# A GRU recurrence: one scan over interleaved pairs for r * n + x, and the candidate's input products made step by step

### Which function is being tuned?

```python
gx = jnp.einsum('blc,gc->blg', x, wih) + bih
def step(hprev, gxt):
    gh = hprev @ whh.T + bhh
    r = jax.nn.sigmoid(gxt[:, :h] + gh[:, :h])
    z = jax.nn.sigmoid(gxt[:, h:2 * h] + gh[:, h:2 * h])
    n = jnp.tanh(gxt[:, 2 * h:] + r * gh[:, 2 * h:])
    hn = (1.0 - z) * n + z * hprev
    return (hn, hn)
...
y = jax.nn.silu(fwd + bwd) * jax.nn.silu(z)
y = jnp.einsum('bld,cd->blc', y, w_out).reshape(B, H, W, C)
return x + y
```

### Which lines change?

The tile of r gets two places per element: 0 in the first (set once at the start), r in the second. The recurrent part of the candidate's pre-activation (`g == 2`) and its input part are written side by side into one PSUM tile, in two buffers by the step's parity. One `tensor_tensor_scan` over the 128 interleaved elements computes `state = data0 * state + data1`: the zero resets it to the recurrent part, and r times that plus the input part is the second result. The tanh reads every second element. The input's products for the candidate are made one step ahead, in 16-column pieces; the ones for r and z stay in 128-column pieces, now in steps 3 to 6 of a half. The four input splits of a half follow its first two steps, two at a time, and the z products of the gate go into two steps instead of three.

```diff
--- before.py
+++ after.py
@@ -47,12 +47,13 @@
 NI = N // WIN
 C = DK * B
 GC = TW * B
-INPUTS = (1, 2, 2, 2, 3, 2, 0, 0)
-SPLITS = (3, 5, 6, 7)
+INPUTS = (0, 0, 0, 2, 2, 2, 2, 0)
+SPLITS = (0, 1)
+FIRST_INPUTS = 3


 AT_HSUM, AT_HSIG, AT_HSILU, AT_ZSIG, AT_ZSILU, AT_GATED, AT_Y = 1, 2, (2, 3), 4, (4, 5), 6, 7
-AT_GATE_Z = (1, 2, 3)
+AT_GATE_Z = (1, 2)
 KS = 6
 EARLY_SLOTS = 3
 UP, DOWN = float(2 ** KS), float(2 ** -KS)
@@ -745,10 +746,9 @@
         x_hi = [[sb(f"x_hi{r}{f}", [D1, TW, B], F16) for f in range(2)] for r in range(2)]
         x_lo = [[sb(f"x_lo{r}{f}", [D1, TW, B], F16) for f in range(2)] for r in range(2)]

-        r = [sb(f"r{c}", [D, C]) for c in range(CH)]
+        r = [sb(f"r{c}", [D, C, 2]) for c in range(CH)]
         z = [sb(f"z{c}", [D, C]) for c in range(CH)]
         zc = [sb(f"zc{c}", [D, C]) for c in range(CH)]
-        t1 = [sb(f"t1{c}", [D, C]) for c in range(CH)]
         cand = [sb(f"cand{c}", [D, C]) for c in range(CH)]
         new = [sb(f"new{c}", [D, C]) for c in range(CH)]
         kept = [sb(f"kept{c}", [D, C]) for c in range(CH)]
@@ -780,15 +780,14 @@


         ps_rz = [[psum(f"ps_rz{c}{f}", [P, 2, DK, TW, B]) for f in range(2)] for c in range(CH)]
-        ps_nx = [[psum(f"ps_nx{c}{f}", [P, DK, TW, B]) for f in range(2)] for c in range(CH)]
-        ps_ns = [psum(f"ps_ns{c}", [P, BANK // B, B]) for c in range(CH)]
+        ps_n = [[psum(f"ps_n{c}{p}", [P, BANK // 2, 2]) for p in range(2)] for c in range(CH)]
         ps_g = psum("ps_g", [P, BANK])
         ps_z = ps_g[0:D, :].rearrange("d (k t) -> d k t", k=2)
         ps_y = ps_g[:, 0:RUN * D].rearrange("p (r d) -> p r d", r=RUN)

         gate_preparation(nc, a, sem, wz_hi, wz_lo, wout, shift, shift_up, ps_g)
-        weight_preparation(nc, a, sem, wh_hi, wh_lo, wx_hi, wx_lo, ps_rz, ps_nx,
-                           zeros=h_lo + h_hi + state + x_lo[0] + x_lo[1], ones_row=h_hi,
+        weight_preparation(nc, a, sem, wh_hi, wh_lo, wx_hi, wx_lo, ps_rz, ps_n[0][0][0:D, 0:2, 0],
+                           zeros=r + h_lo + h_hi + state + x_lo[0] + x_lo[1], ones_row=h_hi,
                            ones=x_hi[0] + x_hi[1])

         block = ctx.enter_context(nc.Block())
@@ -921,7 +920,7 @@


                 act.wait_ge(sem(f"r_ready{c}"), s + 1)
-                act.activation(by_gru(r), ps_rz[c][f][0:D, 0, :, j, :], ACT.Sigmoid, scale=DOWN).then_inc(
+                act.activation(r[c][:, :, 1].rearrange("d (k b) -> d k b", k=DK), ps_rz[c][f][0:D, 0, :, j, :], ACT.Sigmoid, scale=DOWN).then_inc(
                     sem(f"r_done{c}"), 1)
                 act.wait_ge(sem(f"z_ready{c}"), s + 1)
                 act.activation(by_gru(z), ps_rz[c][f][0:D, 1, :, j, :], ACT.Sigmoid, scale=DOWN).then_inc(
@@ -929,7 +928,7 @@
                 act.activation(by_gru(zc), ps_rz[c][f][0:D, 1, :, j, :], ACT.Sigmoid, scale=-DOWN).then_inc(
                     sem(f"zc_done{c}"), 1)
                 act.wait_ge(sem(f"t2_done{c}"), s + 1)
-                act.activation(by_gru(cand), ps_rz[c][f][0:D, 0, :, j, :], ACT.Tanh, scale=DOWN).then_inc(
+                act.activation(cand[c][:, :], ps_n[c][j % 2][0:D, 0:C, 1], ACT.Tanh, scale=DOWN).then_inc(
                     sem(f"cand_done{c}"), 1)

             def gate_step(m, f, j):
@@ -948,8 +947,9 @@
                     for j in range(TW):
                         for c in range(CH):
                             step(c, i, f, j)
-                        if j in SPLITS and not last:
-                            split(SPLITS.index(j) // 2, i + 1, f, SPLITS.index(j) % 2)
+                        if j in SPLITS and not (last and f == 1):
+                            for h in range(2):
+                                split(SPLITS.index(j), i + f, 1 - f, h)
                         if m is not None:
                             gate_step(m, f, j)
                         for c in range(CH):
@@ -960,27 +960,21 @@
                     for j in range(TW):
                         gate_step(m, f, j)

-            for f in range(2):
-                for part in range(4):
-                    split(part // 2, 0, f, part % 2)
+            for part in range(4):
+                split(part // 2, 0, 0, part % 2)
             walk(act, iteration, drain)

         @block.vector
         def _(dve):
             def step(c, i, f, j):
                 s = i * WIN + f * TW + j
-                def by_gru(t):
-                    return t.rearrange("d (k b) -> d k b", k=DK)
-


                 dve.wait_ge(sem(f"r_done{c}"), s + 1)
                 dve.wait_ge(sem(f"n_ready{c}"), s + 1)
-                dve.tensor_tensor(by_gru(t1[c][:, :]), ps_ns[c][0:D, 0:DK, :], by_gru(r[c][:, :]),
-                                  ALU.mult).then_inc(sem(f"t1_done{c}"), 1)
-                dve.wait_ge(sem(f"t1_done{c}"), s + 1)
-                dve.tensor_tensor(ps_rz[c][f][0:D, 0, :, j, :], ps_nx[c][f][0:D, :, j, :], by_gru(t1[c][:, :]),
-                                  ALU.add).then_inc(sem(f"t2_done{c}"), 1)
+                pairs = ps_n[c][j % 2][0:D, 0:C, :].rearrange("d c e -> d (c e)")
+                dve.tensor_tensor_scan(out=pairs, data0=r[c][:, :, :].rearrange("d c e -> d (c e)"), data1=pairs,
+                                       initial=0.0, op0=ALU.mult, op1=ALU.add).then_inc(sem(f"t2_done{c}"), 1)

                 dve.wait_ge(sem(f"z_done{c}"), s + 1)
                 dve.tensor_tensor(kept[c][:, :], z[c][:, :], state[c][:, :], ALU.mult)
@@ -1051,24 +1045,34 @@
                 slot = c * DK + k
                 r = slot // 2
                 w = slot * G3 + g
-                out = (ps_rz[c][f][:, g, k] if g < 2 else ps_nx[c][f][:, k]).rearrange("p t b -> p (t b)")
+                out = ps_rz[c][f][:, g, k].rearrange("p t b -> p (t b)")

                 place = (g % 2) * DK + k
                 first = place % (BANK // GC) == 0
                 hi, lo = (x[r][f][:, :, :].rearrange("d t b -> d (t b)") for x in (x_hi, x_lo))
                 pe.matmul(out, wx_hi[:, w, :], hi, start=first, stop=False, skip_group_check=True)
                 pe.matmul(out, wx_lo[:, w, :], hi, start=False, stop=False, skip_group_check=True)
-                return pe.matmul(out, wx_hi[:, w, :], lo, start=False, stop=g == 2, skip_group_check=True)
+                return pe.matmul(out, wx_hi[:, w, :], lo, start=False, stop=False, skip_group_check=True)
+
+            def candidate_inputs(c, f, j):
+
+                for k in range(DK):
+                    r, w = (c * DK + k) // 2, (c * DK + k) * G3 + 2
+                    out = ps_n[c][j % 2][:, k * B:(k + 1) * B, 1]
+                    hi, lo = x_hi[r][f][:, j, :], x_lo[r][f][:, j, :]
+                    pe.matmul(out, wx_hi[:, w, :], hi, start=(k == 0), stop=False, skip_group_check=True)
+                    pe.matmul(out, wx_lo[:, w, :], hi, start=False, stop=False, skip_group_check=True)
+                    pe.matmul(out, wx_hi[:, w, :], lo, start=False, stop=False, skip_group_check=True)

             def product(c, f, j, g, part, slots=range(DK)):

                 for k in slots:
-                    out = ps_rz[c][f][:, g, k, j, :] if g < 2 else ps_ns[c][:, k, :]
+                    out = ps_rz[c][f][:, g, k, j, :] if g < 2 else ps_n[c][j % 2][:, k * B:(k + 1) * B, 0]
                     w = (c * DK + k) * G3 + g
                     cols = slice(k * B, (k + 1) * B)
                     if part == "hi":

-                        pe.matmul(out, wh_hi[:, w, :], h_hi[c][:, cols], start=(g == 2 and k == 0), stop=False,
+                        pe.matmul(out, wh_hi[:, w, :], h_hi[c][:, cols], start=False, stop=False,
                                   skip_group_check=True)
                         pe.matmul(out, wh_lo[:, w, :], h_hi[c][:, cols], start=False, stop=False, skip_group_check=True)
                     else:
@@ -1109,7 +1113,7 @@
                     parts = [(k, wz, h, n) for k in range(2)
                              for n, (wz, h) in enumerate(((wz_hi, 0), (wz_lo, 0), (wz_hi, 1)))]
                     p = AT_GATE_Z.index(j)
-                    for k, wz, h, n in parts[p * 2:p * 2 + 2]:
+                    for k, wz, h, n in parts[p * 3:p * 3 + 3]:
                         last = pe.matmul(ps_z[:, k].rearrange("d (b t) -> d b t", b=B), wz[:, k, :], xg[f][:, :, h, :],
                                          start=(n == 0), stop=(n == 2))
                     if j == AT_GATE_Z[-1]:
@@ -1120,14 +1124,18 @@

             def iteration(i, m, last):
                 for f in range(2):
-                    ahead = [(g, k) for g in range(G3) for k in range(DK)] if not (last and f == 1) else []
+                    ahead = [(g, k) for g in range(2) for k in range(DK)] if not (last and f == 1) else []
                     for j in range(TW):
                         for c in range(CH):
                             state_products(c, i, f, j)
-                            if j == 0 and ahead:
+                            if j == FIRST_INPUTS and ahead:
```

(16 more changed lines are left out.)

### Where does the old version spend its time?

The page is one execution under the profiler, slowest core; times in us unless marked ns, Lnnn a source line. Parts: engine busy times, 40 slices in busy tenths (PEclk is TensorE's granted clock), DMA queues, the critical chain, the costliest instruction groups (busy, mean ns, idle before and its releaser), DMA issues.

```text
span 8609.1 us, 287161 instructions
## 1 busy us (share of the span) xinstructions
PE 7340.0 (85%) x110034; PEld 6031.3 (70%) x110034; DVE 6123.9 (71%) x22514; ACT 4023.5 (47%) x15092; POOL 2001.9 (23%) x1709
## 2 busy tenths in 40 slices
PE   8999999999999995777777777777888888998888
PEld 6777777777777774666666666666777777777777
DVE  5776777776776764666666666666888888888887
ACT  2333333333333332555555555555556555555555
POOL 5665566666666662000000000000000000000000
PEclk9999999999999996555555555555555555555555
DMA  0111111111111101000000000000111111111111
GB/s 18 17 18 18 18 17 18 17 22 25 22 17 18 17 9 23 17 16 16 16 16 16 16 16 16 16 16 19 56 53 54 54 54 55 55 55 55 55 55 53
DMA packets 481105, 246.65 MB, mean 29 GB/s; under 512 B 317407, under 2 KB 451423, under 8 KB 479169
## 3 DMA queue, kind: packets, MB, share of 16 engines
q1 hardware_dynamic: 480804, 242.66, 11.7%
HBM read 143.48 MB, written 99.09 MB: 28 GB/s over the span
## 4 chain that ended last, share of the span: by engine, by line
PE 40%; ACT 10%; DVE 9%; issue 2%; DMA 0%; ACTq 0%; DVEq 0%
PE ps_rz L1071 10%; PE ps_rz L1075 6%; PE ps_rz L1073 6%; DVE new L990 4%; DVE h_hi L992 4%; ACT z L927 4%; ACT cand L932 4%; PE ps_g L1094 3%; PE ps_ns L1073 3%; PE ps_ns L1071 3%; PE ps_ns L1075 3%; PE ps_g L1113 2%; ACT zc L929 2%; PE ps_rz L1059 1%; PE ps_rz L1061 1%
## 5 line engine op out<-in xcount | busy, mean ns | idle before, releaser
L1071 PE MATMUL ps_rz<-h_hi,wh_hi 97*128 97x16 f16 x18432 | 1589.7, 177 | 996.2 <-DVE h_hi L992 938.3
L1071 PEld LDWEIGHTS ps_rz<-h_hi,wh_hi 97*128 97x128 f16 x18432 | 1219.2, 104 | 1571.8 <-DVE h_hi L992 1556.4
L272 POOL TENSOR_TENSOR p_lo<-prob,p_hi 128x512 fp32r<-128x512 f32 (+1 forms) x1440 | 1750.7, 1218 | 1073.6 <-DVE p_hi L448 1061.8
L328 ACT ACTIVATE prob<-ps_st 128x512 f32<-128x512 f32 (+1 forms) x1440 | 798.7, 555 | 1671.5 <-PE ps_st L607 1550.4
L1073 PE MATMUL ps_rz<-h_hi,wh_lo 97*128 97x16 f16 x18432 | 1541.0, 174 | 0.0
L448 DVE CAST p_hi<-prob 128x512 fp32r<-128x512 f32 (+1 forms) x1440 | 904.9, 629 | 841.9 <-ACT prob L328 835.6
L1073 PEld LDWEIGHTS ps_rz<-h_hi,wh_lo 97*128 97x128 f16 x18432 | 1246.1, 106 | 0.0
L979 DVE TENSOR_TENSOR t<-ps_ns,r 96x64 f32<-96x64 f32 x2304 | 509.1, 221 | 1021.0 <-ACT r L924 1021.0
L914 ACT ACTIVATE hist<-state 96x64 f32<-96x64 f32 x2304 | 735.8, 319 | 1063.5 <-DVE state L994 1063.5
L1075 PE MATMUL ps_rz<-h_lo,wh_hi 96*128 96x16 f16 x18432 | 1211.7, 176 | 0.0
L1073 PE MATMUL ps_ns<-h_hi,wh_lo 97*128 97x16 f16 x9216 | 1047.1, 174 | 0.0
(11 more groups left out here) (159 smaller groups left out, 18368.2 us busy)
## 6 DMA issues: line engine op xcount, KB each, us to landing
state_scratch<-hist SPq DMA_DIRECT2D x288, 192.0 KB, 2.1
xw<-xhat_scratch SPq DMA_DIRECT2D x288, 96.0 KB, 1.9
h_fw<-state_scratch SPq DMA_DIRECT2D x144, 192.0 KB, 2.7
h_rv<-state_scratch SPq DMA_DIRECT2D x144, 192.0 KB, 2.7
xT_raw<-in_xT SPq DMA_DIRECT2D x16, 864.0 KB, 16.6
x_raw<-in_x SPq DMA_DIRECT2D x16, 864.0 KB, 8.7
x_scratch<-x SPq DMA_DIRECT2D x16, 864.0 KB, 5.5
xhat_scratch<-xhT SPq DMA_DIRECT2D x16, 864.0 KB, 16.4
```

The lines of the kernel that those rows point to most:

```text
L272: pool.tensor_tensor(p_lo[:, q, 0:w], prob[:, q, 0:w], p_hi[:, q, 0:w].bitcast(F32), ALU.subtract).then_inc(sem("p_lo_done"), 1)
L328: act.activation(prob[:, g % PB, 0:w], ps_st[g % 2][:, 0:w], ACT.Exp).then_inc(sem("exp_done"), 1)
L1071: pe.matmul(out, wh_hi[:, w, :], h_hi[c][:, cols], start=(g == 2 and k == 0), stop=False, skip_group_check=True)
```

### How long did it take before?

| | |
|---|---|
| time, median of 3 runs | 8610.35 us (8610.13 to 8610.92) |
| the profiled execution's own time / its span | 8610.94 us / 8609.1 us |
| TensorE (PE) busy | 7340.0 us, 85% |
| VectorE (DVE) busy | 6123.9 us, 71% |
| ScalarE (ACT) busy | 4023.5 us, 47% |
| granted TensorE clock, 0 to 3200 us (attention) | 0.98 |
| granted TensorE clock, 3300 to 5800 us (steps alone) and 6300 to 8500 us (steps and gates) | 0.50 in both |
| multiplications r * n in 3300 to 5800 us / in 6300 to 8500 us | 1072 / 974 |
| steps in all (one multiplication r * n each) | 2304 |

### What was expected?

A recurrence step was taken as bound by a loop through four engines, 2.26 us, 2304 times, with VectorE's branch ending last before the tanh. Gain 115 us minus 40 us beside the gates: 75 us less, 8535 us, range 8485 to 8640 us.

### Faster or slower?

Run time went up by 3.1%.

The changed kernel takes 8880.6 us (median of 4 runs, 8874.32 to 8883.48) against 8610.64 us before: 1.0313 times as long, 95% interval 1.0297 to 1.0329. The profiled execution's span is 8877.1 us. The prediction was 8535 us, within 8485 to 8640 us: the wrong side.

A forecast was written before the change was run, and what follows sets the result against it.

The forecast's parts named there:

- The scan's time: VectorE's scan over 128 elements, replacing two operations of 0.49 us: 0.3 us at the same pace per element, about 0.42 at half.
- The gain per step: At the tanh, freed of VectorE's later-ending branch: at most 0.05 us sooner per step, 2304 x 0.05 = 115 us.
- The cost beside the gates: TensorE's twelve extra products lengthen a half window's last step by 0.2 to 0.3 us; about 40 us over 144.
- The rival: Scan over 0.49 us, elements waiting in turn; at 0.6 us, tanh 0.11 us later every step, about 8865 us; slower: 0.21.

### Why was the prediction wrong?

**The main cause.** The change made the kernel slower because TensorE waits for its instructions at 67 turns of the loop that runs steps and gates: 2.4 and 2.9 us at a turn, 354 us on the matmuls and 376 us on the weight loads. The instruction queue moved 13.07 MB instead of 3.06 MB. With the loop left as it is and moved 40 instructions further by twenty matmuls that run once, the gaps and the extra packets vanish and the kernel takes 8499.14 us instead of 8880.6 us. With both loops moved by 40, the gaps leave the gate loop and appear in the loop without gates (8801.23 us). With the scan replaced by the two old operations, and TensorE's program untouched, the gaps stay (9007.92 us). So the cause is instruction fetch on TensorE, set off by where the longer loop begins.

**Why this loop, and only there.** The candidate's input products, made step by step, add 84 matmuls to each half window: (134226 - 110034) / 288. Counted in the program, a matmul with its weight load as two instructions, the loop without gates grows from 1318 to 1654 instructions and the one with gates from 1364 to 1700 (the trace records 1716 a turn, as each matmul of the output projection leaves two records). The extra packets are (13.07 - 3.19) MB / (798 - 195), 16.4 KB each, nine for each of 67 turns: the whole loop comes in again. The Trainium skill, in "Runtime: NRT & Kernel Launch", section "Instruction fetch mechanics", says that an engine's instructions come in blocks of 16 KiB, 256 instructions, and that TensorE's memory holds 2048 of them. It also says that a taken branch whose target is not in the current window of two pages waits for a fetch of the target page. The packets' size agrees, and so does a gap that starts at the branch. The window of two pages does not: where no gaps occur, loops of 1654 and 1700 instructions jump back over more than six blocks without a fetch, and the measurement decides. The loop's length does not explain the gaps, as the same 1700 instructions run with them and without; its place does. The second gap is read here as the end of the block in which the loop begins: three matmuls after the start in the changed kernel, 51 matmuls after it in the run that moved both loops by 40. With the 256 instructions a block that the Trainium skill gives there, this is an estimate of where each loop lies:

| loop, run | instructions | of which in its first block | blocks touched | gaps |
|---|---|---|---|---|
| gates, changed kernel | 1700 | 7 | 8 | 67 |
| gates, 40 later | 1700 | 223 | 7 | none |
| no gates, changed kernel | 1654 | 144 | 7 | none |
| no gates, 40 later | 1654 | 104 | 8 | 67 |

The two starts were estimated apart, and they fit: from the start of the loop without gates to the start of the other the changed kernel's trace has 5007 TensorE records (4987 if the doubled ones count once), which with 144 in the first block puts the gate loop's start 1 to 21 instructions before a block's end, where the gap says 7. In these four cases a loop over seven blocks stays, and one over eight is fetched again, at all 67 jumps back in the changed kernel and at 67 of 71 in the run that moved both loops. That the limit lies between seven and eight is read from these runs by this estimate; why it lies there, and why nine blocks come in, they do not show.

**The scan's time: right.** It was put at 0.42 us if each element costs twice the usual; it takes 425 ns. The one row that the forecast named, 0.22 us for 64 elements, does not give this by itself, as it does not part a fixed cost from the cost per element. Other rows do: an elementwise operation takes 222 ns on 64 elements (new) and 415 ns on 256 (gated), 1.0 ns an element over a fixed 158 ns, and over the same fixed part the scan's 128 elements take 2.1 ns each. The Trainium skill says of this operation, in "DVE: opcode table, instruction layouts, handler registers and perf-mode slots", section "Datapath and trigger behaviour", that it runs at half throughput, because it routes its previous result back to an earlier stage. The trace agrees.

**The gain per step: right in size, the chain behind it incomplete.** The forecast was that the multiplication and addition ended last, and that without them the tanh would start 0.05 us sooner, set by ScalarE's complement of z. The tanh starts 0.11 us after the complement instead of 0.17 us, and steps without gates went from 2.260 to 2.206 us. Undoing the scan alone costs 127 us, a little over the 115 us at which the forecast capped the gain. What the forecast did not have is that VectorE's product of z and the state, which waits for z, now ends last: in a step of the changed kernel's trace at 4601.51, just behind the tanh (4601.49); it is this product that the trace's chain goes through, and by these rows a still earlier tanh would not shorten the step.

**The cost beside the gates: the mechanism right, the size wrong.** The twelve extra products were said to lengthen the last step of a half window by 0.2 to 0.3 us, 40 us in all with a little for the first step. With the gate loop moved and the gaps gone, both steps that hold output projection take 2.27 us, 0.06 us over the rest: 2 x 0.06 x 144 = 17 us. The 1.08 us that the trace drew for the projection, up to the next step's start, was not all work. From the projection's start to the next step's first matmul the kernel before took 1.20 us (7010.51 to 7011.71), and the one with the loop moved 0.94 us (7014.38 to 7015.32): about 0.26 us had been wait for the state, and the extra products fill it first.

**The step that failed** is that the sum held only two terms, the gain per step and the cost beside the gates. It counted the twelve extra products of a step as TensorE time (0.33 us), not as the longer program that they make, and so put instruction fetch at nothing, without a reason. It cost 376 us by the waits on the weight loads, 381 us by the run with the loop moved. With measured terms the sum closes: 8610.6 - 2304 x 0.054 + 17 + 376 = 8879 us, against 8880.6 us.

**The rival's time was hit by accident.** The way to a slower kernel that was named, a scan of 0.6 us, gave about 8865 us, 16 us from the result (without the 40 us that the forecast itself charged beside the gates). The trace refutes it: the scan takes 0.42 us, and the steps without gates are faster. The stretches tell the two apart, the total does not.

### What carries over to other kernels?

Work that fits into an engine's idle time still costs instructions: when a change splits matmuls inside a hardware loop, count the loop's instructions, and look in the profile after for "issue" ahead of the first instructions of a turn and for a grown instruction queue. If both are there, first move the loop with a few instructions that run once, before judging the change by its time (a shorter loop was not tried): here the same change is 3.1% slower or 1.3% faster by where one loop begins. And take two stretches of the recurrence apart before trusting a total.

### What did the runs show of the hardware that was not expected?

Forty TensorE instructions executed once, twenty 16-column matmuls with their weight loads, are worth 381 us of 8880.6 us, because they move the loop's start, by the estimate above, across the border of an instruction block.

A gap's two parts depend on how much of the loop lies ahead of the block's end. With three matmuls there, TensorE stands still for 2.39 and 2.89 us in the turn shown. With 51 matmuls there, in the loop without gates, the second gap shrinks to 0.34 us and the first is 3.84 us in the turn shown; that the rest of the second passes behind the first step's work is likely, but not shown.

The attention loop has issue gaps too, in both kernels alike. The waits after show them ahead of its scores:

```profile
PEld ps_s L606 <- issue: 58.3, 30, 5.9
```

The kernel before has 51.7 us in 28 places there. In the traces of both kernels one turn of that loop has about 1950 TensorE records, more than the 1792 of seven blocks, and ten packets of the instruction queue fall into each turn. So the kernel before very likely pays for instruction fetch too, in its attention stage; no run moved that loop.
